# A transformer layer on one core: projections' rounding work moved between engines, residual rows loaded earlier, last normalisation factors joined

## The diff under test

In the projections the middle parts are rounded by ScalarE in place of VectorE, placed between its copies out of the banks. The norm runs one batch further ahead: that of batch 1 ahead of the first batch, that of batch b + 2 at the end of batch b, and its rows are asked for ahead of the stores of K. The loops over the batches of this stage are written out. In the output stage the residual rows are loaded two blocks ahead, each in front of the attention rows. At the end the factors of blocks 4, 5 and 6 are computed in one step behind all gathers, those of block 7 in another, and ScalarE normalises all columns from 16 on after its expert work.

```diff
+            if not last:
+                load_x(b + 2, B)
             store(K)
             store(KR)
-            if not last:
-                load_x(b + 2, B)
             sp.wait_ge(act_rel, b * 5 + 5)
             sp.dma_start(v_dram[b], vs[:].rearrange("p g s h m -> p (g s h m)")).then_inc(v_out, DMA)
             store(Q)
             store(QR)
 
         load_x(1, 2)
-        with sp.Fori(0, B - 2) as b:
+        for b in range(B - 2):
...
         def batch(b, last):
             for j in range(4):
-                if j == 0 and not last:
-                    ahead.norm(pool, b + 1)
+                if j == 3 and b + 2 < B:
+                    ahead.norm(pool, b + 2)
                 pool.wait_ge(m_ready, b * 4 + (j + 1))
                 pool.tensor_tensor(part[:, j, 2, :], r1[:, j, :], part[:, j, 1, :], ALU.subtract).then_inc(l_ready, 1)
 
+        ahead.norm(pool, 1)
         early(pool)
-        with pool.Fori(0, B - 1) as b:
+        for b in range(B - 1):
...
         transposed(0)
+        ahead.squares(act, 1)
         act.wait_ge(const_ready, 9)
 
         def high(b, j, src):
             act.wait_ge(part_out[j], b * PARTS + 1)
             nc.scalar.copy(part[:, j, 0, :], src).then_inc(h_ready, 1)
 
+        def middle(b, j, ready, n):
+            act.wait_ge(ready, n)
+            nc.scalar.copy(part[:, j, 1, :], r1[:, j, :]).then_inc(m_ready, 1)
+
         def batch(b, last):
             act.wait_ge(pe_done, b * PEN + (PE0 + LATENT + 1))
             nc.scalar.copy(lat[:], ring[3][:]).then_inc(act_rel, 1)
-            if not last:
-                act.wait_ge(rms_step, b * 3 + 3)
-                ahead.squares(act, b + 1)
             act.wait_ge(pe_done, b * PEN + (PE0 + NOPEK + 1))
             high(b, K, ring[NOPEK % 3][:])
             act.wait_ge(rot_ready, b * 2 + 1)
             high(b, KR, rot[:, 0, :])
+            middle(b, K, dve_rel, b * 4 + 3)
             act.wait_ge(v_out, b * DMA + 1)
             for i in range(2):
                 act.wait_ge(pe_done, b * PEN + (PE0 + VAL0 + i + 1))
                 nc.scalar.copy(vs[:, :, 4 * i:4 * i + 4, :, 0:MHD],
                                ring[(VAL0 + i) % 3][:].rearrange("p (s g h m) -> p g s h m", s=4, g=NG, m=MHD)).then_inc(act_rel, 1)
+            middle(b, KR, r1_ready, b * 2 + 1)
             act.wait_ge(pe_done, b * PEN + (PE0 + NOPEQ + 1))
             high(b, Q, ring[NOPEQ % 3][:])
             if not last:
                 transposed(b + 1)
+            middle(b, Q, dve_rel, b * 4 + 4)
+            if b + 2 < B:
+                ahead.squares(act, b + 2)
             act.wait_ge(rot_ready, b * 2 + 2)
             high(b, QR, rot[:, 1, :])
-
-        with act.Fori(0, B - 1) as b:
+            middle(b, QR, r1_ready, b * 2 + 2)
...
+        ahead.normalise(dve, 1)
...
-        def middle(b, j):
-            dve.tensor_copy(part[:, j, 1, :], r1[:, j, :]).then_inc(m_ready, 1)
-
         def batch(b, last):
             rotate(b, 0, ROPEK)
             split(b, K, ring[NOPEK % 3][:], dve_rel)
-            dve.wait_ge(dve_rel, b * 4 + 3)
-            middle(b, K)
             split(b, KR, rot[:, 0, :], r1_ready)
-            dve.wait_ge(r1_ready, b * 2 + 1)
-            middle(b, KR)
-            if not last:
-                ahead.normalise(dve, b + 1)
             split(b, Q, ring[NOPEQ % 3][:], dve_rel)
-            dve.wait_ge(dve_rel, b * 4 + 4)
-            middle(b, Q)
             rotate(b, 1, ROPEQ)
             split(b, QR, rot[:, 1, :], r1_ready)
-            dve.wait_ge(r1_ready, b * 2 + 2)
-            middle(b, QR)
-
-        with dve.Fori(0, B - 1) as b:
+            if b + 2 < B:
+                ahead.normalise(dve, b + 2)
...
             for t in range(NBLK):
                 if t + 2 < NBLK:
+                    sp.wait_ge(x1_in[t % 2], (t // 2 + 1) * DMA)
+                    sp.dma_start(acc[:, (t + 2) * TT:(t + 3) * TT, :], rows(x1, t + 2)).then_inc(x1_in[t % 2], DMA)
                     load_y(t + 2)
-                if 1 <= t and t + 1 < NBLK:
-                    sp.wait_ge(x1_in[(t + 1) % 2], (t + 1) // 2 * DMA)
-                    sp.dma_start(acc[:, (t + 1) * TT:(t + 2) * TT, :], rows(x1, t + 1)).then_inc(x1_in[(t + 1) % 2], DMA)
                 if t + 2 < NE:
                     load_w(t + 2)
...
+    LATE = EARLY // TT
+    FACTORS = [(t, t + 1) for t in range(LATE)] + [(LATE, NBLK - 1), (NBLK - 1, NBLK)]
+    MOST = TT * max(hi - lo for lo, hi in FACTORS)
+
+    def factors_of_col(s):
+        return next(n for n, (lo, hi) in enumerate(FACTORS) if s < hi * TT)
...
-            def rsqrt(t):
-                pool.wait_ge(mv_ready, t * TT + TT)
-                cols = slice(t * TT, (t + 1) * TT)
-                pool.tensor_tensor(ve[:, cols], mv[:, cols, 1], eps[:], ALU.add).then_inc(rs_step, 1)
-                pool.wait_ge(rs_step, t + 1)
-                pool.tensor_tensor(rstd[:, cols], ve[:, cols], mhalf[:], ALU.pow).then_inc(rs_step2, 1)
-                pool.tensor_tensor(nm[:, cols], zero[:], mv[:, cols, 0], ALU.subtract).then_inc(rs_step2, 1)
-                pool.wait_ge(rs_step2, 2 * t + 2)
+            def rsqrt(n):
+                lo, hi = FACTORS[n]
+                pool.wait_ge(mv_ready, hi * TT)
+                cols, w = slice(lo * TT, hi * TT), (hi - lo) * TT
+                pool.tensor_tensor(ve[:, cols], mv[:, cols, 1], eps[:, 0:w], ALU.add).then_inc(rs_step, 1)
+                pool.wait_ge(rs_step, n + 1)
+                pool.tensor_tensor(rstd[:, cols], ve[:, cols], mhalf[:, 0:w], ALU.pow).then_inc(rs_step2, 1)
+                pool.tensor_tensor(nm[:, cols], zero[:, 0:w], mv[:, cols, 0], ALU.subtract).then_inc(rs_step2, 1)
+                pool.wait_ge(rs_step2, 2 * n + 2)
                 pool.tensor_tensor(nb[:, cols], nm[:, cols], rstd[:, cols], ALU.mult).then_inc(rs_ready, 1)
 
             for t in range(NBLK):
                 gather(t)
-                if t >= 1:
+                if 1 <= t <= LATE:
                     rsqrt(t - 1)
-            rsqrt(NBLK - 1)
+            for n in range(LATE, len(FACTORS)):
+                rsqrt(n)
...
-                act.wait_ge(rs_ready, s // TT + 1)
+                act.wait_ge(rs_ready, factors_of_col(s) + 1)
...
-                if k in finish_at:
+                if k in finish_at and finish_at[k] - 2 * TT < EARLY:
                     normalise(finish_at[k] - 2 * TT)
-            for i in range(max(finish_at.values()) + 1, NCOL + 2 * TT):
-                normalise(i - 2 * TT)
+            for s in range(EARLY, NCOL):
+                normalise(s)
```

More of the change, by code:

```diff
@@ L878, in batch @@
                 transposes(b + 1, False)
-        with pe.Fori(0, B - 1) as b:
+        for b in range(B - 1):
             batch(b, False)
@@ L1826, in sem @@
             return ctx.enter_context(nc.semaphore("ex_" + name))
-        eps, mhalf = sb("eps", [P, TT]), sb("mhalf", [P, TT])
+        eps, mhalf = sb("eps", [P, MOST]), sb("mhalf", [P, MOST])
         rows = flat.rearrange("p (n d) -> p n d", d=D)
@@ L1838, in experts @@
         hT_hi, hT_lo = sb("hT_hi", [P, 2, DC, P], F32R), sb("hT_lo", [P, 2, DC, P], F32R)
-        zero = sb("zero", [P, TT])
+        zero = sb("zero", [P, MOST])
         psX, psH = ([ps(f"{n}{i}") for i in range(2)] for n in ("psX", "psH"))
```

## What the kernel has to compute

```python
# x: (4, 1024, 256), float32
x = layernorm(x + linear_attention(x))               # 16 heads of 64, elu + 1 features
x = x + mla(rmsnorm(x, w_ln1))                       # causal softmax attention, 16 heads
x = x + moe(rmsnorm(x, w_ln2))                       # shared expert + top 2 of 7 experts
out = layernorm(x)

def mla(xn):                                         # per batch of 1024 rows
    kv_lat, q_lat = xn @ W_kvd, xn @ W_qd
    k, q = kv_lat @ W_ku, q_lat @ W_qu
    v = kv_lat @ W_vu
    k_rope, q_rope = rope(xn @ W_ropek), rope(q_lat @ W_ropeq)
    ...                                              # scores, causal softmax, @ v, @ W_o
```

## Where the time went without the edit

| what | value |
|---|---|
| median of three runs | 1645.71 us |
| profiled execution | 1645.33 us, its span 1643.6 us |
| PE busy | 1477.7 us (90%) |
| DVE busy | 1022.4 us (62%) |
| ACT busy | 755.2 us (46%) |
| POOL busy | 326.3 us (20%) |
| 583 to 610 us (projections): PE, DVE, ACT, POOL busy | 20.18, 23.20, 12.18, 11.47 us; DMA share 0.65 |
| 610 to 637 us: PE, DVE, ACT, POOL busy | 21.05, 21.63, 12.17, 11.46 us; DMA share 0.89 |
| 1620 to 1644 us (end): PE, DVE, ACT, POOL busy | 1.19, 8.44, 6.13, 11.17 us; DMA share 0.36 |

### One profiled run, no edit

How to read it: one execution, slowest core, us unless ns; L and a number is a source line. 1 busy time by engine, 2 the same in 40 slices (tenths; PEclk the granted TensorE clock), 3 DMA queues, 4 the chain that set the end, 5 groups by cost and what they waited for, 6 DMA issues and landing times. The chain is left out here.

```text
span 1643.6 us, 25970 instructions
## 1 busy us (share of the span) xinstructions
PE 1477.7 (90%) x8925; PEld 995.6 (61%) x8925; DVE 1022.4 (62%) x1829; ACT 755.2 (46%) x1772; POOL 326.3 (20%) x406
## 2 busy tenths in 40 slices
PE   6899999999998768699999999986988789999993
PEld 5677787886886544244444444432347667888882
DVE  6628428338334487877777677664426766568776
ACT  3512422323231234057777777764755333555543
POOL 3100100010010243200000000000017567206236
PEclk9999999999998989599999999997999789999996
DMA  4000100100002168714424324381235314435434
GB/s 144 26 26 1 51 26 0 51 0 26 27 25 62 51 229 270 232 47 92 99 70 99 94 69 106 88 272 51 72 110 190 131 62 156 143 105 182 126 104 128
DMA packets 101518, 157.95 MB, mean 96 GB/s; under 512 B 14324, under 2 KB 76148, under 8 KB 97828
## 3 DMA queue, kind: packets, MB, share of 16 engines
q1 hardware_dynamic: 95148, 139.75, 28.2%
q0 software_dynamic: 6144, 16.79, 3.2%
q10 hardware_dynamic: 120, 0.02, 0.0%
HBM read 89.97 MB, written 66.06 MB: 95 GB/s over the span
## 5 line engine op out<-in xcount | busy, mean ns | idle before, releaser
L1104 DVE TENSOR_REDUCE sm_mx<-sm_psMax 128x2 f32<-128x1024 f32 (+3 forms) x384 | 354.0, 954 | 144.7 <-PE sm_psMax L1209 71.1
L1170 ACT ACTIVATE pt<-sm_psS 128x512 f32<-128x512 f32 (+3 forms) x768 | 340.4, 494 | 157.0 <-PE sm_psS L1272 120.6
L1269 PE MATMUL sm_psS<-sm_qs,sm_ks 99*128 99x512 bf16 (+3 forms) x768 | 228.5, 330 | 24.1 <-DMA sm_qs<-sm_mt 21.0
L1206 PE MATMUL sm_psMax<-sm_ks,sm_qs 96*128 96x512 bf16 (+3 forms) x768 | 215.2, 343 | 17.6 <-DVEq L1095 10.9
L1269 PEld LDWEIGHTS sm_psS<-sm_qs,sm_ks 99*128 99x128 bf16 x768 | 72.5, 97 | 186.5 <-ACT pt L1170 122.1
L1251 PE MATMUL sm_psO<-pt,sm_vp 128*32 128x512 f32 (+3 forms) x1536 | 163.5, 498 | 0.4 <-ACT sm_yb L1143 0.4
L1206 PEld LDWEIGHTS sm_psMax<-sm_ks,sm_qs 96*128 96x128 bf16 x768 | 72.8, 101 | 73.8 <-DVE sm_mx L1104 24.7
L474 PE MATMUL psX<-xs,kf 128*128 128x257 f32 x512 | 115.9, 380 | 0.0
L526 PE MATMUL psX<-kx,qf 128*128 128x256 f32 x512 | 114.1, 384 | 0.0
L1272 PE MATMUL sm_psS<-sm_mask_t,sm_ident 128*128 128x128 bf16 x512 | 107.9, 221 | 0.0
L526 PEld LDWEIGHTS psX<-kx,qf 128*128 128x128 f32 x512 | 98.5, 193 | 14.5
(11 more groups left out here) (267 smaller groups left out, 2842.9 us busy)
## 6 DMA issues: line engine op xcount, KB each, us to landing
x_slots<-sm_clear SPq DMA_DIRECT2D x2, 4864.0 KB, 21.6
qf<-x_slots SPq DMA_DIRECT2D x76, 128.0 KB, 2.1
y_slots<-qf SPq DMA_DIRECT2D x76, 128.0 KB
v_rows<-lp_vs SPq DMA_DIRECT2D x4, 2048.0 KB, 12.3
sm_vp<-v_rows SPq DMA_DIRECT2D x16, 512.0 KB
y_cols<-sm_yb SPq DMA_DIRECT2D x32, 256.0 KB, 2.4
qf<-y_cols SPq DMA_DIRECT2D x8, 1024.0 KB, 5.7
k_parts<-qf SPq DMA_DIRECT2D x24, 256.0 KB, 2.8
```

The source lines that it names most:

```text
L1104: dve.tensor_reduce(mx[par][:, part, i, 2 * jj:2 * jj + 2], psA[u % 2][:, :, 0:w], AX.X, ALU.max).then_inc(max_used, 1)
L1170: nc.scalar.activation(pt[:, k % 3, j, 0:n], psB[(k * GH + j) % 3][:, 0:n], ACT.Exp).then_inc(e_ready, 1)
L1206: last = pe.matmul(psA[u % 2][:, a, 0:w], q[0:QK_ROWS, j, i * P:(i + 1) * P], kk[0:QK_ROWS, j, part * HALF:part * HALF + w], start=True, s ...
L1269: done = pe.matmul(psB[(k * GH + j) % 3][:, 0:n], ks[g][:, j, i * P:(i + 1) * P], qs[g][:, j, q0:q0 + n], start=True, stop=not diagonal)
```

## Measured

Faster: a run takes 0.54% less time than it did.

With all changes the kernel took 1639.9 us (median of 17 runs, 1635.6 to 1643.17) against 1647.85 us before (17 runs, 1642.74 to 1652.38). The ratio is 0.9946, with a 95% interval of 0.9937 to 0.9956. In time that is 8.9 us off 1647.85 (7.3 to 10.4 us), so the kernel got faster.

A forecast was written before the change was run, and what follows sets the result against it. It took VectorE to pace the projections, residual-row waits the output stage, and late normalisation and crowded stores the end. Gains of about 4, 6 and 0 us sum to 10: 1645.7 - 10 gives 1636 us, range 1628 to 1643 us.

The forecast's parts named there:

- its three terms: Whole kernel: projections about 4 us sooner, output stage 6 us, end 0 us; the sum is 10 us.
- The end: forecast 0 us: Program end: gathers finish about 4 us sooner, but the last block is normalised hardly sooner and stores crowd: 0 us.
- The output stage: forecast 6 us: Output stage: earlier loads remove 10.8 us of VectorE waits; GpSimd needs about 10 of 12 us per block, leaving 6 us.
- The projections: forecast 4 us: Projections: batches of about 26, 26 and 22.7 us, start delayed some 3.5 us, end about 4 us sooner in all.
- the price on ScalarE: Projections: four roundings of about 1.0 us each, and squares ahead of q's high part, make the next latent copy late.
- The rival of the prediction: ScalarE serial, batches 2 us longer, end 3 us worse, output stage gives only 3 us: about 1653 us; chance of slower 0.08.

## Review

### Why the prediction was right in the sum, and which steps of it failed

The forecast was 1636 us, faster by 10 us; measured were 8.9 us. The sum held partly by luck: two of its three terms missed in opposite directions, by about as much, and the third came out through errors that cancelled.

**The main cause of the measured gain.** It comes from three places that add up: 4.5 us at the end of the program, 2.3 us in the projections and 1.5 us in the output stage, each timed with that part of the change alone, 8.3 us together. Only the end is clear of the noise by itself (2.6 to 6.3 us); the projections' interval is 0 to 4.8 us, the output stage's runs from 1.0 us slower to 4.1 us faster. The end is the largest: GpSimd's closing drain of 8.16 us, which the engine goes through when its part of the last block ends, had been the last thing to finish, and it now starts earlier because GpSimd, without two factor steps between its gathers, finishes its work sooner. With only the last factors joined, the kernel took 1644.21 us against 1648.05 us (a ratio of 0.9973, 0.9962 to 0.9984), and its profile shows 3.1 us less from the first gather to the end.

**The end: forecast 0 us, profiled 3.0 us. This step failed.** It said that GpSimd finishes about 4 us sooner, but that the last columns are normalised hardly sooner and so nothing comes of it. Its facts were right. GpSimd issued its last gather 4.1 us sooner after the first (43.8 in place of 47.9 us), the last normalisation ended 0.3 us sooner in the same count, and twelve columns in one step cost 2.38 us for the power, not the three times 1.0 to 1.2 us of single steps. What was wrong is that the path to the end was taken to run over the last normalisation and its store. In the kernel before it ran over GpSimd: behind its last factors GpSimd drains for 8.16 us at the close of the block, and the barrier of all engines came at 1643.5 us, 2.8 us after the last store had landed. Joining the factors started that drain 4.1 us sooner after the first gather, and the end went to the stores. With all changes in place and GpSimd made to wait for the last normalised column, a wait that no data needs, the program ended 8.33 us behind that column in place of 3.36 us, and took 1643.85 us, 3.6 us more by the ratios (0.9968 against 0.9946) and 4.9 us more in the profiles. That shows the mechanism from the other side. The Trainium skill, in "VectorE: DVE Perf Modes" under "The DRAIN you can't avoid", gives about 12 ns for the drains that the runtime itself puts ahead of and behind a kernel, on all five engines. The drains here stand on the kernel's own line that closes the block, and their lengths are these: 7 ns on SyncE, 0.22 us on VectorE, 8.16 us on GpSimd.

**The output stage: forecast 6 us, between nothing and 2 us found. This step was mis-sized.** The forecast took 10.8 us of waits for residual rows and kept 6 us, on the ground that GpSimd needs 10 of the 12 us of a block. The waits did go, all of them. They came back as others: the attention rows, now issued behind the residual rows, took 7.1 us to land in place of 5.7 us, and TensorE's weight loads waited 6.7 us for them in place of 2.9 us; VectorE's waits for the output product grew from 9.9 to 17.0 us. Loading the rows earlier and nothing else gave a ratio of 0.9991 (0.9975 to 1.0006). From the stage's first instruction on VectorE to the seventh block's sum it took 88.45 to 92.42 us in four kernels with the old loads and 87.78 to 89.36 us in four with the new. That the order of the two loads is what costs the rest was only argued; it wasn't tried.

**The projections: forecast 4 us, 3.6 to 3.9 us found in the profiles, 2.3 us (0 to 4.8) timed alone.** The size held, and VectorE did pace a batch, but the parts of the sum didn't hold. Three batches of 26.8 us were to become 26, 26 and 22.7 us, a gain of 5.7 us. They had taken 26.8, 28.3 and 26.7 us and now took 25.3, 25.3 and 21.6 us, a gain of 9.7 us, of which some 1.6 us are TensorE's clock: in the second batch before, the first product took 8.70 us in place of 7.13 us, at a granted clock of 0.50 in its first 3 us. Against that the start was delayed by 5.2 us (17.1 in place of 11.8 us to the first rotation) and not by 3.5 us, because the rows of the second batch, asked for at 559.51 us, let ScalarE start on them only at 567.31 us. And the last batch, counted on for the rest of the 4 us, became 0.8 us longer (22.2 in place of 21.4 us), as ScalarE waited 2.74 us in it for the store of the values of the batch before. That these errors cancelled is luck.

**What inside the projections helps.** Moving the middle parts does, moving the norm takes part of that back. With the middle parts on ScalarE and the norm in its old place the stretch took 107.91 us, against 111.26 us with both and 115.05 us before. In full, all changes without the early norm took 1637.47 us, a ratio of 0.9922 (0.9903 to 0.9941) against 0.9946 (0.9937 to 0.9956); its stretch took 109.94 us, though TensorE's clock fell in two of its batches and cost 4.5 us. The early norm takes TensorE's wait of 4.95 us away (with the middle parts alone it is still 3.16 us), but on VectorE it puts a scaling of 4.06 us right ahead of the next batch's first rotation. In its old place the scaling (5.67 us) stands where VectorE would otherwise wait 3.6 us for ScalarE, and the next rotation waits 0.66 us. The prediction looked for the price on ScalarE, in squares that make the next latent copy late. In the running batches they don't: the squares end at 594.9 us, the addition on VectorE that ScalarE needs next at 595.0 us. The loops over the batches were written out in every kernel with the middle parts moved, and that wasn't tried alone. In the kernel before, at the turn from the first batch to the second, VectorE waited 2.27 us for TensorE and TensorE 1.10 us for ScalarE, so nothing is seen there that the loop itself costs.

**The rival of the prediction**, ScalarE as the serial engine with batches 2 us longer, didn't come about: ScalarE was busy 17.7 of 27 us in the stretch from 583 us on, and batches shrank. It does stand on the path in the middle of a batch, where VectorE waits 3.6 us for it.

### What to carry to other kernels

Look at what the engines do when a block closes before calling the last store the end: an engine whose drain is long should get its last instruction early, even by moving unrelated work of its own forward. When a wait on one load is taken away by issuing it earlier, count the load that now stands behind it. And a move that frees the pacing engine should be tried without a second one that serves the same wait: here the second took back a third to a half of what the first gave. Before two profiles of a stage are compared, the granted clock in both should be read: here it was worth 1.6 to 4.5 us in a stretch of 110 us.

### What the runs showed of the hardware

- GpSimd's drain at the close of the stage with the indirect DMAs took 8.16 us, and still 7.90 us when GpSimd had been idle for 6 us. At the close of the softmax stage of the kernel before it took 0.36 us. At the close of the output stage it took 3.68 us, but GpSimd's last instruction was still running for all of that. Whether the indirect DMAs make the difference wasn't tried.
- With all changes a VectorE addition of two float32 operands in SBUF took 1.22 us alone and 2.71 us (from 592.30 us) while GpSimd subtracted (from 591.79 us, for 2.13 us); a subtraction with one operand in PSUM stayed at 1.2 us. The Trainium skill, in "SBUF — State Buffer" under "SBUF: two separate sides", says that a VectorE operation with two SBUF inputs and a GpSimd operation that reads SBUF take a shared pair of ports in turn, each for its whole length. The trace agrees for this pair: the addition ended 1.1 us after GpSimd's subtraction, about its own length alone. Another pair shows no such wait: a VectorE subtraction of two SBUF operands at 596.12 us took 1.23 us while GpSimd raised 128x8 numbers to a power (595.27 to 596.93 us).
- In the kernel before, VectorE's rounding of a middle part took 0.69 us, but 2.50 us (from 575.97 us) while GpSimd subtracted (574.88 to 577.92 us), and ended 0.55 us behind that subtraction. So what the move took off VectorE is more than the roundings' own length.
- TensorE's 16 products of 128x512 took 7.13 us at a granted clock of 1.00 and 8.7 to 9.5 us where it was 0.50 for the first 3 to 5 us of them; the fall came during or soon after a wait of TensorE of 3.2 to 5.0 us.
- The linear attention, whose instructions are the same in all eight kernels, ended up to 3.3 us sooner or later from one execution to the next. The output stage's length varied by up to 6 us; in its last part, from the seventh sum to the next stage, it took 22.2 us where the granted clock was at the full level and 26.0 to 26.3 us where it was 0.50.
